# Inverse roots of a cross attention moved from VectorE to ScalarE and GpSimd, with a new order of the work

**Trace summary.** The page is one execution under the profiler, slowest core; times in us unless marked ns, Lnnn a source line. Parts: engine busy times, 40 slices in busy tenths (PEclk is TensorE's granted clock), DMA queues, the critical chain, the costliest instruction groups (busy, mean ns, idle before and its releaser), DMA issues. The chain is left out here.

```text
span 1109.8 us, 25454 instructions
## 1 busy us (share of the span) xinstructions
PE 916.3 (83%) x8803; PEld 576.3 (52%) x8803; DVE 848.7 (76%) x1933; ACT 749.5 (68%) x1503; POOL 634.6 (57%) x586
## 2 busy tenths in 40 slices
PE   2689989745999994488998888899989988779986
PEld 1356666522444442135666666666666666634465
DVE  7768778557666667479999999999999996477631
ACT  2267787959555555368998888888989887661031
POOL 4144554522677884648877777767788674302515
PEclk9889999956999997679999999999999999979688
DMA  7411110040000000545344444545543443060150
GB/s 273 83 15 19 17 24 6 1 163 0 23 21 21 21 8 1 86 77 82 67 75 81 73 74 81 87 87 87 87 74 68 71 83 56 4 259 1 63 137 26
DMA packets 177616, 71.67 MB, mean 65 GB/s; under 512 B 156536, under 2 KB 174439, under 8 KB 176686
## 3 DMA queue, kind: packets, MB, share of 16 engines
q1 hardware_dynamic: 176072, 67.49, 29.5%
q0 software_dynamic: 1440, 2.82, 0.7%
HBM read 26.44 MB, written 8.77 MB: 32 GB/s over the span
## 5 line engine op out<-in xcount | busy, mean ns | idle before, releaser
L1502 POOL TENSOR_TENSOR e_p_lo<-e_probs,e_p_hi 128x1024 f16<-128x1024 f32 x64 | 136.2, 2129 | 123.1 <-ACT e_probs L1721 115.0
L1825 DVE TENSOR_REDUCE e_neg_max<-e_row_scores 128x1 f32<-128x512 f32 x256 | 168.8, 682 | 13.6 <-PE e_row_scores L1558 11.9
L1709 ACT ACTIVATE e_p_hi<-e_scores 128x512 f16<-128x512 f32 x256 | 151.3, 611 | 12.6 <-PE e_scores L1579 12.0
L1578 PE MATMUL e_scores<-e_q_stack,e_k_stack 128*128 128x256 f16 x512 | 126.0, 275 | 12.8 <-DVE e_p_lo L1832 10.3
L405 POOL TENSOR_TENSOR b_p_lo<-b_probs,b_p_hi 128x512 f16<-128x512 f32 x64 | 74.0, 1156 | 96.6 <-ACT b_probs L556 95.7
L1579 PE MATMUL e_scores<-e_q_high,e_k_high 128*128 128x256 f16 x512 | 125.3, 274 | 0.0
L1479 POOL TENSOR_TENSOR e_raw<-e_raw,e_inv 128x512 f32<-128x512 f32 x96 | 97.4, 1043 | 29.6 <-DVE e_inv L1776 29.6
L1497 POOL TENSOR_TENSOR e_natural<-e_raw,e_natural 128x512 f16<-128x512 f32 x96 | 109.7, 1157 | 7.2 <-ACT e_natural L1672 4.6
L1600 PE MATMUL e_mix<-e_v_cols,e_p_hi 128*128 128x65 f16 x1024 | 109.0, 194 | 2.3 <-DVE e_attended L1844 2.3
L1601 PE MATMUL e_mix<-e_v_cols,e_p_hi 128*128 128x64 f16 x1024 | 109.2, 196 | 0.0
L1602 PE MATMUL e_mix<-e_v_cols,e_p_lo 128*128 128x65 f16 x1024 | 108.7, 193 | 0.0
(11 more groups left out here) (393 smaller groups left out, 2758.5 us busy)
## 6 DMA issues: line engine op xcount, KB each, us to landing
e_k_high<-e_k_stack SPq DMA_DIRECT2D x64, 128.0 KB, 3.0
e_q_high<-e_q_stack SPq DMA_DIRECT2D x32, 128.0 KB, 2.9
w<-in_w SPq DMA_DIRECT2D x2, 2048.0 KB, 10.2
c_w<-in_w SPq DMA_DIRECT2D x17, 192.0 KB, 2.4
placed_scratch<-in_no_rows SPq DMA_DIRECT2D x1, 2313.0 KB, 18.3
a_mask_q<-in_mask_q SPq DMA_DIRECT2D x4, 512.0 KB, 8.2
a_mask_k<-in_mask_k SPq DMA_DIRECT2D x1, 2048.0 KB, 13.9
parts_scratch<-a_parts SPq DMA_DIRECT2D x8, 256.0 KB, 2.2
```

What stands on the lines that cost most here:

```text
L1502: nc.gpsimd.tensor_tensor(p_lo[q % 2][1][:], probs[:], p_hi[q % 2][1][:], ALU.subtract).then_inc(lo_done[1], 1)
L1578: pe.matmul(out, k_stack[par][:, h, cols], q_stack[par][:, h, :], start=(kt % 2 == 0), stop=False, skip_group_check=True)
L1709: act.activation(p_hi[q % 2][head][:, at, :], bank[:], ACT.Exp).then_inc(exp_done, 1)
L1825: dve.tensor_reduce(neg_max[q % 2][:, i % 4:i % 4 + 1], row_scores[n % RBANKS][:], AX.X, ALU.max, negate=True).then_inc(max_done, 1)
```

**Old kernel.**

| | us |
|---|---|
| Time, median of 3 runs | 1112.08 (1107.92 to 1112.78) |
| The profiled execution's own time | 1111.57 |
| Its span | 1109.8 |
| PE (TensorE) busy | 916.3, 83% |
| DVE (VectorE) busy | 848.7, 76% |
| ACT (ScalarE) busy | 749.5, 68% |
| POOL (GpSimd) busy | 634.6, 57% |

**Task.**

```python
def rmsnorm(x, gamma, eps=1e-08):
    n = jnp.linalg.norm(x, axis=-1, keepdims=True) * x.shape[-1] ** (-0.5)
    return x / jnp.maximum(n, eps) * gamma
...
xn = layernorm(x, ln_x_g, ln_x_b)          # 8 batches x 256 rows x 128
ln = layernorm(latents, ln_l_g, ln_l_b)    # 8 batches x 256 rows x 128
q = (ln @ Wq).reshape(b, m, h, d).transpose(0, 2, 1, 3)      # 16 heads of 64
kv = jnp.concatenate([xn @ Wkv, ln @ Wkv], axis=1).reshape(b, n + m, 2, h, d)
...
qn = rmsnorm(q, qn_g) * scale
kn = rmsnorm(k, kn_g)
sim = jnp.einsum('bhid,bhjd->bhij', qn, kn)
...
attn = jax.nn.softmax(sim.astype(jnp.float32), axis=-1).astype(sim.dtype)
out = jnp.einsum('bhij,bhjd->bhid', attn, v)
...
return out @ Wout + bout
```

**Change tried.** The roots leave VectorE. VectorE clamps the 48 sums in one operation; ScalarE takes their logarithm, the exponential of -0.5 times it, and the square of that; GpSimd does one Newton step of three operations (refine). The sums have two buffers. ScalarE's tables are loaded by hand, one set with logarithm and exponential for the whole attention, and at eight other places of the kernel. Of the six casts of a unit, GpSimd does four (keys 2 and 3 and the two of queries) instead of two. In unit 0 VectorE does the multiplications and subtractions and ScalarE all casts. The additions of the output bias move behind unit 0's Newton step in GpSimd's list, and all engines have a new `CYCLE` and an `OPENING` that lists units 0 and 1 (and parts of 2 and 3) one by one.

```diff
-ROOT_STEPS = 12
-RSQRT_BITS = float(0x5f3759df)
+POOL_CASTS = range(6 - 4, 6)
 ...
 CYCLE = {
 ...
     "DVE": (
-        "n1> r9 k1<< r10 r11 k2<< k3<< n2> r12 L0 L1 q0<< q1<< root0<< gain0<< root1<< gain1<< r13 root2<< n3> root3<< L2 "
-        "root4<< L3 root5<< v0< v1< root6<< root7<< r14 n0 root8<< r15 root9<< L4 root10<< root11<< v2< r0< r1< L5 v3< "
-        "r2< o0> r3< r4< r5< L6 r6< k0<<< r7< r8< L7"
+        "r8 r9 k1<< n2> r10 r11 L0 k2<< k3<< L1 n3> q0<< gain0<< gain1<< q1<< clamp0<< L2 r12 r13 v0< L3 r14 o0> r15 n0 "
+        "v1< r0< r1< L4 L5 r2< r3< v2< v3< r4< n1 L6 r5< r6< k0<<< r7< L7"
     ),
     "POOL": (
-        "P2> low1< low2< low3< norm4< norm5< P3> hi4< low4< hi5< low5< P0 P1 norm0<< norm1<< norm2<< norm3<< low0<<"
+        "low0< hi2< hi3< P2> low1< low2< low3< hi4< P3> norm5< hi5< low4< low5< P0 nw0<< norm0<< norm1<< norm2<< norm3<< "
+        "P1 norm4<<"
     ),
 ...
 OPENING = {
+    "DVE": (
+        "k0.0 k1.0 k2.0 k3.0 q0.0 q1.0 clamp0.0 gain0.0 gain1.0 norm0.0 norm1.0 low0.0 low1.0 norm2.0 norm3.0 norm4.0 "
+        "low2.0 k0.1 low3.0 norm5.0 k1.1 k2.1 low4.0 k3.1 low5.0 q0.1 q1.1 clamp0.1 gain0.1 gain1.1 v0.0 v1.0 v2.0 v3.0 "
 ...
+    "POOL": (
+        "nw0.0 bias0.0 bias1.0 bias2.0 bias3.0 nw0.1 norm0.1 norm1.1 norm2.1 low0.1 low1.1 norm3.1 hi2.1 hi3.1 norm4.1 "
 ...
+            def refine(u):
+                steps = keep["steps"]
+                pool.wait_ge(powered, 3 * (u + 1))
+                nc.gpsimd.tensor_tensor(newton[:], newton[:], sum_sq[u % 2][:], ALU.mult).then_inc(steps, 1)
+                pool.wait_ge(steps, keep["steps_so_far"] + 1)
+                nc.gpsimd.tensor_scalar(newton[:], newton[:], -0.5, 1.5, ALU.mult, ALU.add).then_inc(steps, 1)
+                pool.wait_ge(steps, keep["steps_so_far"] + 2)
+                nc.gpsimd.tensor_tensor(inv[:], newton[:], first[:], ALU.mult).then_inc(inv_done, 1)
+                keep["steps_so_far"] += 2
 ...
+            def power(u, n):
+                if n == 0:
+                    act.wait_ge(summed_sq, sums[("clamp", 0, u)])
+                    act.activation(logs[:], sum_sq[u % 2][:], ACT.Ln).then_inc(powered, 1)
+                    return
+                act.wait_ge(powered, 3 * u + n)
+                if n == 1:
+                    if u:
+                        act.wait_ge(inv_done, u)
+                    act.activation(first[:], logs[:], ACT.Exp, scale=-0.5).then_inc(powered, 1)
+                else:
+                    act.activation(newton[:], first[:], ACT.Square).then_inc(powered, 1)
 ...
+            act.preload_act_table_set("natural_log_exp_and_others")
             for name, i, u in program("ACT"):
 ...
-            def invert(u, n):
 ...
+            def clamp(u):
+                dve.wait_ge(summed_sq, sums[("q", 1, u)])
+                total = sum_sq[u % 2]
+                dve.tensor_scalar(total[:], total[:], 1e-16, None, ALU.max, ALU.add, accum_out=clamped_sum[:]).then_inc(summed_sq, 1)
```

More of the change, by code:

```diff
@@ L200, in _ @@
         def _(act):
+            act.preload_act_table_set("sqrt_and_others")
             act.wait_ge(var_done, 1)
@@ L568, in step @@
                         take_rows(b + 1)
+            act.preload_act_table_set("exp_and_others")
             take_rows(0)
@@ L1014, in silus @@
                         act.wait_ge(logits_done, 1)
+                        act.preload_act_table_set("sigmoid_and_others")
                         act.activation(score[:].rearrange("p t e -> p (t e)"), misc[:], ACT.Sigmoid).then_inc(scored, 1)
@@ L1018, in silus @@
                     context_squares(4 + (3 * c + 1) // 2, 4 + (3 * c + 4) // 2)
+            act.preload_act_table_set("silu_and_others")
             silus(0)
@@ L1244 @@
     "PE": (
-        "r9 k2<< s0 r10 s1 r11 k3<< w4> m1 w5> r12 s2 r13 m2 q0<< q1<< w6> s3 w7> s4 s5 a1> s6 v0< v1< w0 s7 r14 s8 r15 "
-        "w1 a2> a3> s9 s10 v2< w2 m3 s11 r0< r1< v3< r2< o0> r3< s12 r4< k0<<< r5< s13 r6< m0< w3 r7< a0 s14 r8< s15 "
-        "k1<<<"
+        "r8 k1<< w5> r9 s0 m1 s1 k2<< r10 r11 k3<< w6> s2 w7> m2 q0<< q1<< s3 s4 w0 s5 a2> r12 r13 a3> s6 v0< o0> r14 s7 "
+        "r15 v1< w1 s8 s9 s10 m3 r0< r1< a0 v2< r2< w2 v3< r3< s11 s12 w3 r4< s13 m0< k0<<< r5< r6< s14 a1 s15 w4 r7<"
     ),
     "ACT": (
-        "k1<< h15> f15> k2<< k3<< m1 h0 h1 f0 m2 f1 q0<< q1<< h2 f2 h3 f3 h4 h5 a1> f4 f5 v0< v1< h6 h7 h8 f6 f7 a2> f8 "
-        "h9 a3> v2< f9 h10 m3 f10 f11 v3< hi0<< hi1<< hi2<< h11 h12 hi3<< f12 k0<<< h13 m0< f13 a0 f14 h14"
+        "k1<< f15> m1 h0 h1 f0 k2<< k3<< f1 m2 f2 q0<< h2 q1<< h3 f3 h4 a2> f4 a3> ln0<< ln1<< ln2<< h5 v0< f5 h6 f6 "
+        "hi0<< f7 v1< h7 h8 h9 m3 f8 f9 a0 v2< hi1<< f10 h10 v3< f11 h11 h12 f12 m0< h13 k0<<< f13 h14 h15 a1 f14"
     ),
     "DVE": (
[3 rows of a table removed]
+        "r8 r9 k1<< n2> r10 r11 L0 k2<< k3<< L1 n3> q0<< gain0<< gain1<< q1<< clamp0<< L2 r12 r13 v0< L3 r14 o0> r15 n0 "
+        "v1< r0< r1< L4 L5 r2< r3< v2< v3< r4< n1 L6 r5< r6< k0<<< r7< L7"
     ),
     "POOL": (
-        "P2> low1< low2< low3< norm4< norm5< P3> hi4< low4< hi5< low5< P0 P1 norm0<< norm1<< norm2<< norm3<< low0<<"
+        "low0< hi2< hi3< P2> low1< low2< low3< hi4< P3> norm5< hi5< low4< low5< P0 nw0<< norm0<< norm1<< norm2<< norm3<< "
+        "P1 norm4<<"
     ),
     "SP": (
-        "turn0< turn1< turn2< copy0< m1 m2 turn3< copy1< copy2< turn4< turn5< copy3< copy4< mask0< copy5< m3 m0<"
+        "turn0< turn1< mask0< m1 turn2< turn3< copy0< copy1< turn4< turn5< m2 copy2< copy3< copy4< copy5< m3 m0<"
     ),
@@ L1266 @@
 OPENING = {
[5 rows of a table added]
+    ),
+    "ACT": (
[5 rows of a table added]
+    ),
+    "DVE": (
[5 rows of a table added]
+    ),
+    "POOL": (
+        "nw0.0 bias0.0 bias1.0 bias2.0 bias3.0 nw0.1 norm0.1 norm1.1 norm2.1 low0.1 low1.1 norm3.1 hi2.1 hi3.1 norm4.1 "
+        "low2.1 low3.1 hi4.1 norm5.1 hi5.1 low4.1 low5.1 P0.0 nw0.2 norm0.2 norm1.2 P1.0 norm2.2 norm3.2 norm4.2"
+    ),
+    "SP": (
+        "mask0.0 turn0.0 turn1.0 turn2.0 turn3.0 copy0.0 copy1.0 turn4.0 turn5.0 copy2.0 copy3.0 copy4.0 copy5.0 turn0.1 "
+        "turn1.1 m0.0 copy0.1 copy1.1 turn2.1 turn3.1 m1.0 m2.0 turn4.1 turn5.1 mask0.1 copy2.1 copy3.1 copy4.1 copy5.1 "
+        "m3.0 m0.1"
+    ),
 }
@@ L1290, in program @@
             if not 0 <= u < UNITS or (name, i, u) in seen:
+                continue
+            if engine == "POOL" and u == 0 and name in ("norm", "low", "hi"):
                 continue
@@ L1349, in attend_layer1 @@
         squares = [sb(f"squares{i}", [P, HU, D1], F32) for i in range(2)]
-        sum_sq = sb("sum_sq", [P, 6 * HU], F32)
+        sum_sq = [sb(f"sum_sq{i}", [P, 6 * HU], F32) for i in range(2)]
         inv, newton = sb("inv", [P, 6 * HU], F32), sb("newton", [P, 6 * HU], F32)
-        halved = sb("halved", [P, 6 * HU], I32)
+        logs, first, clamped_sum = sb("logs", [P, 6 * HU], F32), sb("first", [P, 6 * HU], F32), sb("clamped_sum", [P, 1], F32)
         natural = sb("natural", [P, 6, HU, P], F16)
@@ L1369, in attend_layer1 @@
         mixed = mix[:, :, 0:QT * (D1 + 1)].rearrange("p i (t c) -> p i t c", t=QT)
-        cleared, fixed, biased = sem("cleared"), sem("fixed"), sem("biased")
+        cleared, biased = sem("cleared"), sem("biased")
         misc_ready, misc_taken = [sem(f"misc_ready{i}") for i in range(MBANKS)], [sem(f"misc_taken{i}") for i in range(MBANKS)]
@@ L1374, in attend_layer1 @@
             "summed_sq", "inv_done", "normed", "hi_done", "low_done", "v_high"))
+        powered = sem("powered")
         mask_in = [sem(f"mask_in{i}") for i in range(2)]
@@ L1384, in attend_layer1 @@
         lo_done = [sem(f"lo_done{i}") for i in range(2)]
-        q_hi_done = sem("q_hi_done")
+        pool_hi_done = sem("pool_hi_done")
         uses = misc_uses()
+        casts = counted(program("ACT"), {"hi": lambda event: 1})
+        pool_casts = counted(program("POOL"), {"hi": lambda event: 1})
+        sums = counted(program("DVE"), {"k": lambda event: 1, "q": lambda event: 1, "clamp": lambda event: 1})
         exps = counted(program("ACT"), {"h": lambda event: 1, "f": lambda event: 1})
@@ L1402, in _ @@
                 sp.dma_start(k_high[par][MROW1:MROW1 + 1, :, :],
-                             io["ones"].rearrange("o (h a) s -> o h (a s)", a=2)).then_inc(fixed, 16)
-                sp.dma_start(q_high[par][MASK1:MASK1 + 1, :, :], io["ones"][:, 0:HU, :]).then_inc(fixed, 16)
+                             io["ones"].rearrange("o (h a) s -> o h (a s)", a=2)).then_inc(high_in, 16)
+                sp.dma_start(q_high[par][MASK1:MASK1 + 1, :, :], io["ones"][:, 0:HU, :]).then_inc(high_in, 16)
             def masks(u):
@@ L1465, in _, with bias @@
                 nc.gpsimd.memset(k_high[par][:].bitcast(F32), 0.0).then_inc(cleared, 1)
-            pool.wait_ge(keep["late_in"], 32)
-            for g in range(4):
+            def bias(g):
+                if g == 0:
+                    pool.wait_ge(keep["late_in"], 32)
```

(49 more changed lines are left out.)

**After the run.** Change in run time: -4.9%.

| | before | changed |
|---|---|---|
| Time, median | 1110.57 us (1107.92 to 1112.78) | 1055.53 us (1053.81 to 1058.70) |
| Ratio to before, 95% interval | | 0.9509 (0.9473 to 0.9544) |
| The profiled execution's own time / its span | 1111.57 / 1109.8 us | 1056.8 / 1055.0 us |
| First matmul of the attention | 434.7 us | 435.2 us |
| First to last of the 64 results of the attention | 500.0 to 964.4 us | 485.1 to 910.1 us |

The kernel became 55 us faster. The span splits into three parts at the normalised results of the attention, `e_attended`, of which there are 64, four a unit. This is VectorE's line of them, for the kernel before and for the changed one: count, duration in ns (min, median, max), start of the first and of the last in us.

What follows compares the result with a forecast made beforehand. The prediction took VectorE to set the pace at 30 us a unit, with TensorE the limit after the change. It took 33 us from the loop and 5 from the opening: 1112 less 38, 1074 us, range 1055 to 1095.

Steps and rivals of the forecast that it cites:

- VectorE set the pace, and the roots were the load to take off: Steady stretch, 560 to 800 us: VectorE, busy 232.78 of 240 us, sets the pace; four of six lines cost 5.2 us a unit.
- The small steps cost much because they wait while VectorE is held: Root steps on VectorE: tiny operations, one 1681 ns in the mean, another 325 on the same shape, mostly waiting.
- 29.1 to 24.6 us a unit on VectorE: VectorE's busy time in the loop: about 4.5 us a unit off, with one clamp left and some overlap counted out.
- 27.8 us a unit in the loop: Second cross attention's loop: 27.8 us a unit instead of 30, over about 15 units 33 us saved.
- TensorE stays at 27.0 and becomes the limit: Loop: TensorE's busy time stays 27.0 us a unit and becomes the limit once VectorE is relieved.
- 5 us from the opening: Attention's start, 455 to 485 us: own order, first unit's norms and subtractions on VectorE, save 5 us.
- The hand-over from engine to engine as the way to a slower kernel: Root crossing VectorE, ScalarE, GpSimd: queue waits delay 16 units 1 us each beyond VectorE's gain, about 1128 us; slower 0.04.
- Tables loaded by hand count as nothing: Loads of tables placed by hand: counted as no change in time.

**Why the prediction was right in its direction and short in its size.**

It forecast 1074 us (1055 to 1095) and faster; 1055.53 us was measured, at the lower end of that range.

- **VectorE set the pace, and the roots were the load to take off: right.** It was busy for 232.78 of 240 us in the steady stretch, and 23.1 of TensorE's 24.0 idle us there were waits for VectorE. With the roots alone moved, the old order kept and the logarithm put where the clamp is already done, no wait of TensorE for VectorE is left, and the kernel took 1068.25 us (ratio 0.9647): this relief of VectorE is the main cause, 40 of the 55 us. Eleven steps of the same kind that nothing reads, put onto VectorE in the changed kernel, brought TensorE's waits for VectorE back (37.1 us) and took the kernel to 1154.93 us.
- **The small steps cost much because they wait while VectorE is held: right, and shown.** The clamp of 128x48 elements takes 203 ns in the form with an accumulated output, and 1464 ns in the median in the plain form, where each of the 14 that met a running operation of GpSimd ends 0.04 or 0.05 us behind it. A root step with two inputs in SBUF took 1.87 us beside such an operation and 0.20 without one. The Trainium skill, SBUF — State Buffer, section "Who interferes with whom", has the rule: VectorE and GpSimd share a pair of ports, and in a two-port mode the one that issues first holds it for its whole instruction while the other blocks. It says that a plain `tensor_scalar` can enter such a mode, and the form that also writes out its accumulator cannot. It also says that a VectorE operation with two inputs in SBUF contends with a GpSimd operation that reads SBUF. The trace agrees in all three forms, by the durations above. Not every step waited: of the 91 in the steady stretch of the kernel before, 24 met an operation of GpSimd.
- **29.1 to 24.6 us a unit on VectorE: right.** 24.5 was measured. ScalarE came to 26.0 (26.3 forecast), GpSimd to 24.2 (24.5).
- **27.8 us a unit in the loop: a little too long.** It is 27.4 in the steady stretch, and the loop from first to last result lost 39.4 us where 33 were forecast. The step that failed is "TensorE stays at 27.0 and becomes the limit": TensorE's busy time was 26.2 us a unit in the changed kernel for the same matmuls. A busy time read in a kernel that waits elsewhere was no floor here; why it shrank is not shown. TensorE is then busy for 229.45 of 240 us and stands for 10.3 of the others until the DMA of the queries has landed, so that it is the fullest engine, as forecast, at a lower figure. ScalarE follows with 227.22.
- **5 us from the opening: the term that was mis-sized.** The first result comes 15.4 us earlier after the first matmul. Without the opening the kernel took 1067.33 us and its first result came 11.9 us later, so 12 of the 15.4 us are the opening's. (The loop behind it is 4.3 us longer than without it, which leaves 7.3 us for the attention as a whole.) The runs do not part its two reasons, the order and unit 0's norms and subtractions on VectorE. Only the smallest piece lies ahead of the first row scores, where those norms and subtractions stand: the row scores start at 467.5 us instead of 471.2 in the kernel before. The first scores follow 5.6 us later instead of 11.4, the first result 12.0 us after those instead of 17.4. Without the opening the last two are 11.8 and 14.9. VectorE took the first five reductions of the row scores without a break, 467.9 to 471.0 us, where before a subtraction of values that waited for ScalarE stood among them, 471.8 to 476.8. In that stretch, 455 to 485 us, TensorE ran 147 matmuls instead of 52, at a granted clock of 0.89 instead of 0.61.
- **The hand-over from engine to engine as the way to a slower kernel: it did not turn the change, and it is real.** In the changed kernel GpSimd stands under 0.1 us a unit before each of its Newton steps. But the row scores do wait for the end of the queries' way: TensorE stands 1.2 us a unit before the first of them until the queries' copy has landed, a wait that the kernel before did not have in its steady stretch. How much of it comes from the roots' new way is not shown. With the logarithm four exponentials too early in the old order, ScalarE stood 1.5 us a unit and the kernel took 1093.25 us instead of 1068.25. With the roots back on VectorE in the new order, GpSimd waited up to 6.8 us a unit for their end, and the kernel took 1145.73 us, slower than before.
- **Tables loaded by hand count as nothing: nothing contradicts it.** Either trace has eleven loads of 1283 ns, now one for the attention and ten elsewhere, and behind the last result of the attention the span is 144.9 us instead of 145.4. No run changes the tables alone.

What the new order and the casts are worth apart from the opening is hidden in the times. The roots moved alone took 1068.25 us, and the same with the new order and four casts on GpSimd but no opening 1067.33. Yet the attention, from its first matmul to the start of the last part of the kernel, takes 534.0 us before, 496.3 with the roots moved alone, 488.5 with the new order and the casts, and 481.2 with the opening too. So in one profiled execution each, the three steps are worth 37.7, 7.8 and 7.3 us. The last part, whose program is the same in the last three, took 134.4, 138.7 and 138.6 us, and that hid the second step. Of the 4.3 us between the first two of these, 3.5 lie in one stage of 285 matmuls, 47.2 us at a granted clock of 0.83 against 43.7 at 0.97. Whether this repeats from run to run is not shown. What stays open is the share of the casts. Putting two casts back on ScalarE cost 44 us (1099.40), but by slots that made GpSimd wait 29.2 of 240 us, not by ScalarE's load.

**What to carry to other kernels.**

Count the small operations of the engine that sets the pace by their measured durations, not their sizes: when one shape takes 200 ns here and 1.7 us there, look at what the engine beside it was doing, and either move the work or choose a form that doesn't wait for it, as the clamp with the accumulated output does here (203 ns against 1464). When a chain of steps is moved to in-order engines, its place in their lists decides as much as its cost: a few places in one list were worth 25 us of 1093. And when one engine is relieved, read the next limit off a run, by what the fullest engine then waits for: the busy times of the others can shrink too, as TensorE's did from 27.0 to 26.2 us a unit.

**What the runs showed that I had not expected.**

Operations of GpSimd lengthen VectorE's large operations too, and are lengthened by them. In the changed opening VectorE's first multiplications and subtractions ran beside the bias additions of GpSimd; the timeline of VectorE, then of GpSimd:

```profile
445.42 3.41 DVE L1846 TENSOR_TENSOR e_raw<-e_raw,e_inv 128x512 f32<-128x512 f32 x2 [0.71 <-POOL e_inv L1523]
448.75 3.42 DVE L1852 TENSOR_TENSOR e_natural<-e_raw,e_natural 128x512 f16<-128x512 f32 x2
452.09 1.28 DVE L1846 TENSOR_TENSOR e_raw<-e_raw,e_inv 128x512 f32<-128x512 f32 x2
...
445.34 6.28 POOL L1513 TENSOR_TENSOR xr<-xr,bout 128x512 f32<-128x512 f32 x4
```

Pairs that take 1.28 us alone took 3.4 until GpSimd was done at 451.6, and GpSimd's four additions, 4.94 us before the change, took 6.28: both sides lost. The four VectorE operations took about 4 us longer; whether the opening is longer by as much is not shown.

TensorE's granted clock was lower in the kernels that stalled. From 560 to 800 us it was 0.99 of full speed, the higher of its two levels (1.2 and 2.4 GHz), in the changed kernel, where TensorE was busy for 229.45 us, and 0.91 in the mean, between the two, with the steps that nothing reads, where it was busy for 202.57 and stood up to 2.1 us at a time behind VectorE. Busy time alone does not decide it: the kernel before had 216.03 us at 0.99, the one with two casts back on ScalarE 215.17 at 0.94, with waits of up to 3.3 us. So part of what a stalled order costs can be slower matmuls; the runs do not separate the two.
